# A transformer block on one core: another form of the last chunk's gate, two blocks joined, marks shared with ScalarE, expert weights in pieces

### Which function is being tuned?

```python
x = x + xattn(layernorm(x), ctx)      # 64 batches x 32 queries x 256; 257 keys of width 192; 16 heads of 16
x = x + attn(layernorm(x))            # hp = tanh(x @ W); scores = hp @ proj; masked softmax over earlier rows (64 of them)
                                      # out = tanh(concat(x, context) @ concat_w.T + concat_b); the first two rows stay as they are
x = x + ffn(layernorm(x))             # 8 experts, the 2 best of each row
# ffn:
gate_logits = x @ Wg.T                # 2048 rows x 8
comb = top-2 of softmax(gate_logits), divided by their sum
for e in range(8):
    a, b = split(x @ W1[e].T + b1[e]) # 256 -> 2 x 512
    out += ((a * sigmoid(b)) @ Wo.T + bo) * comb[..., e]
```

### What was edited?

The last chunk's gate no longer takes normalised rows. `raised` transposes the rows of xb as they are, `weighed` multiplies them with Wg (rows as the stationary operand), and `best(3)` subtracts the rows' mean times the column sums of Wg (`s8`, from a product with ones made once in chunk 0). The factor 1/std is positive and doesn't alter the order; it is multiplied into the differences (`gs`, `gl`) before the softmax. The last chunk is still normalised for the experts, all of it on ScalarE, as chunk 2 now is. Ranks, marks and list of the last chunk move into the first block; `gs` and `gl` come behind them. Of the column marks A16, half of those of chunks 2 and 3 are made on ScalarE (`columns`: Abs, then Relu of one minus it). Experts 6 and 7 and the biases are loaded in pieces at earlier points where their places come free. The experts' and the last phase's code is otherwise as before.

```diff
--- before.py
+++ after.py
         def by_vector(c):
 
-            return 3 if c == 3 else 2
+            return 2 * (c < 2)
+
+        yv_done = (0, 2, 4, 4, 4)
+        yn_done = (0, 2, 4, 8, 12)
...
             for k in range(2):
                 t.wait_ge(u_ab, 2 * c + k + 1)
+                if (c, k) in ((2, 0), (3, 1)):
+                    t.wait_ge(u_as, c - 1)
                 for j in range(4 * k, 4 * k + 4):
                     mm = t.matmul(pI[:, 0:128], Bv[:, j, :], A16[:, j, :], start=(c == 0 and j == 0),
                                   stop=(c == 3 and j == 7), skip_group_check=True)
...
-            link(v.tensor_copy(rf[:, :, :, :], rq[:, :, :, :]))
+            v.tensor_copy(rf[:, c % 2, :, :, :], rq[:, :, :, :]).then_inc(u_rf, 1)
+            v.wait_ge(u_rf, c + 1)
...
         def marks(v, c):
 
             if c:
                 v.wait_ge(u_iv, c)
             for k in range(2):
-                v.tensor_tensor(Bv[:, 4 * k:4 * k + 4, :].rearrange("p j (e t) -> p j e t", t=16),
-                                oht[:, k, :, :].unsqueeze(3).broadcast_to([128, 4, E, 16]),
-                                T16[:, 4 * k:4 * k + 4, :].unsqueeze(2).broadcast_to([128, 4, E, 16]), ALU.mult)
-                v.tensor_tensor(A16[:, 4 * k:4 * k + 4, :], i16[:, :].unsqueeze(1).broadcast_to([128, 4, 128]),
-                                rf[:, 0, k, :].unsqueeze(2).broadcast_to([128, 4, 128]), ALU.is_equal).then_inc(u_ab, 1)
+                mine = c < 2 or (c == 3) != (k == 1)
+                ins = v.tensor_tensor(Bv[:, 4 * k:4 * k + 4, :].rearrange("p j (e t) -> p j e t", t=16),
+                                      oht[:, c % 2, k, :, :].unsqueeze(3).broadcast_to([128, 4, E, 16]),
+                                      T16[:, 4 * k:4 * k + 4, :].unsqueeze(2).broadcast_to([128, 4, E, 16]), ALU.mult)
+                if mine:
+                    ins = v.tensor_tensor(A16[:, 4 * k:4 * k + 4, :], i16[:, :].unsqueeze(1).broadcast_to([128, 4, 128]),
+                                          rf[:, c % 2, 0, k, :].unsqueeze(2).broadcast_to([128, 4, 128]), ALU.is_equal)
+                ins.then_inc(u_ab, 1)
+
+        def columns(a, c, k):
+
+            for j in range(4 * k, 4 * k + 4):
+                a.activation(A16[:, j, :], i16[:, :], ACT.Abs, scale=-1.0, bias=rf[:, c % 2, 0, k, j - 4 * k:j - 4 * k + 1]
+                             ).then_inc(u_aa, 1)
+            a.wait_ge(u_aa, 4 * (c - 1))
+            a.activation(A16[:, 4 * k:4 * k + 4, :], A16[:, 4 * k:4 * k + 4, :], ACT.Relu, scale=-1.0,
+                         bias=cst[:, C_ONE:C_ONE + 1]).then_inc(u_as, 1)
+
+        area(158, 167)
+        xh = put("xh", [128, 2, 2, 128], F32R)
+        xl = put("xl", [128, 2, 2, 128], F32R)
+        WoT = put("WoT", [128, 4, C])
+        area(199, 207.75)
+        sg = put("sg", [128, 2, 512])
+        gg = put("gg", [128, 2, 512])
...
@@ -1059,16 +1142,33 @@
                     load_expert(e)
                 for e in range(5, E):
                     load_bias(e)
+                def load_piece(e, first, last):
+                    sp.dma_start(W1[:, 4096 * e + first:4096 * e + last].bitcast(F32),
+                                 w1_d[e].rearrange("p a k n -> p (a k n)")[:, first:last]).then_inc(w_r, 16)
+
                 sp.wait_ge(u_y, 8)
                 load_expert(5)
-                for c in range(3):
-                    store_y(c)
+                load_piece(6, 0, 512)
+                load_piece(6, 3584, 4096)
+                store_y(0)
+                sp.wait_ge(u_t, 8)
+                sp.wait_ge(u_b2, 4)
+                load_bias(1)
+                store_y(1)
+                sp.wait_ge(u_o, 6)
+                load_piece(7, 0, 1024)
+                load_piece(7, 2048, 3072)
+                sp.wait_ge(u_h, 8)
+                load_piece(6, 512, 1536)
+                sp.wait_ge(u_sc, 4)
+                load_bias(0)
+                store_y(2)
                 sp.wait_ge(u_o, 8)
-                load_expert(6)
-                load_expert(7)
+                load_piece(6, 1536, 3584)
+                load_piece(7, 1024, 2048)
+                load_piece(7, 3072, 4096)
                 store_y(3)
-                sp.wait_ge(u_b2, 4)
-                for e in range(5):
+                for e in range(2, 5):
                     load_bias(e)
...
+                def raised():
+                    for p in range(2):
+                        b = take("t3", 3, p)
+                        t.wait_ge(u_x3, 6 + p + 1)
+                        for h in range(2):
+                            for jj in range(2):
+                                o = 256 * h + 128 * jj
+                                mm = t.transpose(b[:, o:o + 128], xb[:, 12 + 2 * p + jj, 128 * h:128 * h + 128], ident)
+                        mm.then_inc(f_t, 1)
+
+                def weighed():
+                    b = take("g", 3)
+                    for p in range(2):
+                        t.wait_ge(f_hi, 6 + p + 1)
+                        for jj in range(2):
+                            o = E * (2 * p + jj)
+                            for h in range(2):
+                                x = 256 * h + 128 * jj
+                                mm = t.matmul(b[:, o:o + E], gh[:, p, x:x + 128], WgT[:, h, 0:E],
+                                              start=(h == 0), stop=(h == 1), skip_group_check=True)
+                    mm.then_inc(f_gm, 1)
+
...
                                           start=(h == 0), stop=(h == 1), skip_group_check=True)
@@ -1199,6 +1316,10 @@
                 def turned_back(c):
 
                     t.wait_ge(f_gc, c + 1)
+                    if c == 0:
+                        for h in range(2):
+                            t.matmul(bank("g", 0)[:, 256:256 + E], cst[:, C_ONE:C_ONE + 128], WgT[:, h, 0:E],
+                                     start=(h == 0), stop=(h == 1), skip_group_check=True)
                     t.transpose(bank("g", c)[:, 128:256], gc[:, :], ident).then_inc(f_g, 1)
...
                     if k == 5:
                         take("idle")
-                        t.wait_ge(u_z, 8)
                         busy(2)
-                        t.wait_ge(f_mv, 16)
+                        raised()
                         busy(1)
-                        rank(t, 2, take("r", 2))
-                    if 0 <= k - 2 < 4:
+                        weighed()
+                    if 0 <= k - 2 < 3:
                         lifted(k - 2)
                     if 0 <= c < 4:
                         crossed(c)
-                    if 0 <= k - 2 < 4:
+                    if 0 <= k - 2 < 3:
                         gated(k - 2)
                     if 0 <= c < 4:
                         mixed(c)
-                    if 0 <= k - 2 < 4:
+                    if 0 <= k - 2 < 3:
                         turned_back(k - 2)
+                rank(t, 2, take("r", 2))
+                rank(t, 3, take("r", 3))
+                busy(2)
                 slots(t, 2)
+                busy(1)
+                slots(t, 3)
+                busy(1)
+                b = take("inv")
+                t.wait_ge(r_sel, 2)
+                t.matmul(b[:, 0:40], iT[:, :], sel[:, :], start=True, stop=True).then_inc(r_i, 1)
+                busy(2)
...
                     v.wait_ge(f_r, 3 * c + 2)
-                    for j in range(by_vector(c)):
+                    for j in range(2):
                         n = 4 * c + j
                         v.tensor_scalar(yn[:, j, :], xb[:, n, :], mv[:, n, 0:1], rs[:, n:n + 1],
                                         ALU.subtract, ALU.mult).then_inc(f_yv, 1)
-
-                def gate_in():
-
-                    v.wait_ge(f_t, 8)
-                    v.wait_ge(f_gm, 3)
-                    v.tensor_copy(gh[:, 1, :], bank("t3", 3, 1)[:, :]).then_inc(f_hv, 1)
...
                 def best(c):
                     k = slice(4 * c, 4 * c + 4)
-                    v.wait_ge(f_g, c + 1)
-                    v.tensor_copy(gl[:, k, :], bank("g", c)[:, 128:256].rearrange("p (n e) -> p n e", e=32)[:, :, 0:E]
-                                  ).then_inc(f_gl, 1)
+                    if c == 3:
+                        link(v.tensor_tensor(um[:, :, :], bc(mv[:, k, 0]), s8[:, :].unsqueeze(1)
+                                             .broadcast_to([128, 4, E]), ALU.mult))
+                        v.wait_ge(f_gm, 4)
+                        v.tensor_tensor(gl[:, k, :], bank("g", 3)[:, 0:4 * E].rearrange("p (n e) -> p n e", e=E),
+                                        um[:, :, :], ALU.subtract).then_inc(f_gl, 1)
+                    else:
+                        v.wait_ge(f_g, c + 1)
+                    if c == 0:
+                        link(v.tensor_copy(s8[:, :], bank("g", 0)[:, 256:256 + E]))
+                    if c < 3:
+                        v.tensor_copy(gl[:, k, :], bank("g", c)[:, 128:256].rearrange("p (n e) -> p n e", e=32)[:, :, 0:E]
```

(153 more changed lines are left out.)

14 lines of the change are left out of this document (removed).

### Where does the old version spend its time?

How to read it: one execution, slowest core, us unless ns; L and a number is a source line. 1 busy time by engine, 2 the same in 40 slices (tenths; PEclk the granted TensorE clock), 3 DMA queues, 4 the chain that set the end, 5 groups by cost and what they waited for, 6 DMA issues and landing times. The chain is left out here.

```text
span 624.0 us, 21700 instructions
## 1 busy us (share of the span) xinstructions
PE 597.4 (96%) x8364; PEld 485.3 (78%) x8364; DVE 460.8 (74%) x1081; ACT 335.8 (54%) x735; POOL 323.6 (52%) x474
## 2 busy tenths in 40 slices
PE   8999999999999999999999999996999999998786
PEld 3788878888788887888886788873678888874565
DVE  3687877888678886777776766999699977773453
ACT  3677868878688876877775246531223333321121
POOL 3457858787677786688963221110433333306661
PEclk9999999999999999999999999996999999999889
DMA  8624543766355846964400994129434334435774
GB/s 236 162 66 112 169 157 120 237 179 205 110 183 162 215 141 188 220 215 132 138 3 3 374 409 165 35 80 392 144 128 144 128 127 131 136 106 157 212 205 119
DMA packets 65204, 102.10 MB, mean 164 GB/s; under 512 B 15408, under 2 KB 42096, under 8 KB 64080
## 3 DMA queue, kind: packets, MB, share of 16 engines
q1 hardware_dynamic: 59808, 86.42, 42.8%
q0 software_dynamic: 4432, 13.50, 8.0%
q10 hardware_dynamic: 864, 0.79, 0.6%
HBM read 69.42 MB, written 31.26 MB: 161 GB/s over the span
## 5 line engine op out<-in xcount | busy, mean ns | idle before, releaser
L537 DVE TENSOR_SCALAR Pm<-scores 128x514 f32<-128x514 f32 x128 | 88.1, 688 | 57.0 <-PE scores L750 56.9
L653 ACT ACTIVATE Pm<-Pm,nm 128x257 f32<-128x257 f32 x256 | 116.2, 507 | 2.5 <-DVE nm L542 2.5
L542 DVE TENSOR_REDUCE nm<-Pm 128x2 f32<-128x514 f32 x128 | 87.5, 684 | 2.2
L1621 POOL DMA_INDIRECT Xg<-y_d,inv x39 | 37.2, 954 | 87.1 <-PE scores L1807 70.6
L648 ACT ACTIVATE PT<-bank 128x512 f32<-128x512 f32 x64 | 38.3, 599 | 74.5 <-PE bank L761 74.5
L731 PE MATMUL bank<-hA,wH 128*128 128x258 f32 x256 | 75.3, 305 | 0.1
L738 PE MATMUL bank<-wH,hA 128*128 128x256 f32 x256 | 74.3, 301 | 0.5 <-DVE PT L549 0.5
L761 PE MATMUL bank<-cst,Pm 128*128 128x128 f32 x512 | 70.0, 279 | 0.0
L731 PE MATMUL bank<-hA,wL 128*128 128x258 f32 x256 | 69.2, 281 | 0.0
L738 PE MATMUL bank<-wL,hA 128*128 128x256 f32 x256 | 68.9, 281 | 0.0
L1822 PE MATMUL bank<-W,xh 128*128 x208 | 66.7, 401 | 1.1 <-DVE xl L1729 1.1
(11 more groups left out here) (261 smaller groups left out, 1432.7 us busy)
## 6 DMA issues: line engine op xcount, KB each, us to landing
w_d<-whl SPq DMA_DIRECT2D x64, 256.0 KB, 3.5
W<-w_d SPq DMA_DIRECT2D x8, 2048.0 KB, 15.5
g_d<-gg SPq DMA_DIRECT2D x39, 256.0 KB
wst<-in_W1T SPq DMA_DIRECT2D x32, 256.0 KB, 3.4
cx<-in_ctxT SPq DMA_DIRECT2D x31, 258.0 KB, 2.9
cx<-in_ctxT SPq DMA_DIRECT2D x62, 129.0 KB, 3.5
bb<-in_b SPq DMA_DIRECT2D x8, 512.0 KB, 12.6
xb<-in_x SPq DMA_DIRECT2D x4, 512.0 KB, 4.7
```

Of the source, the lines that this page charges most:

```text
L537: v.tensor_scalar(Pm[:, i % 2, 2 * p:2 * p + 2, :], S4[:, 2 * p:2 * p + 2, 0:NK], -CLAMP, CLAMP, ALU.max, ALU.min).then_inc(s_cl, 1)
L542: v.tensor_reduce(nm[:, i % 2, 2 * p:2 * p + 2], Pm[:, i % 2, 2 * p:2 * p + 2, :], AX.X, ALU.max, negate=True).then_inc(s_nm, 1)
L653: a.activation(Pm[:, i % 2, g, :], Pm[:, i % 2, g, :], ACT.Exp, bias=nm[:, i % 2, g:g + 1]).then_inc(s_ex, 1)
L1621: g.indirect_dma_start(out=Xg[:, i % 3, :], out_offset=None, in_=y_d, in_offset=bass.IndirectOffsetOnAxis(ap=inv[:, i:i + 1], axis=0)).the ...
```

### How fast was the old version?

| | |
|---|---|
| timed runs | 624.68, 625.48, 625.68 us |
| profiled execution | 625.93 us, its span 624.0 us |
| busy over the span | TensorE 96%, VectorE 74%, ScalarE 54%, GpSimd 52% |
| first real product of the experts | 443.78 us |
| 412 to 430 us: TensorE, VectorE, ScalarE busy | 14.27, 17.22, 4.97 of 18.00 us |
| 430 to 447 us: TensorE, VectorE, ScalarE busy | 13.96, 12.13, 3.10 of 17.00 us |
| granted TensorE clock, 421 to 424, 424 to 427, 427 to 433, 433 to 436, 436 to 439 us | 1.00, 0.63, 0.50, 0.66, 1.00 |
| DMA share, 400 to 412, 412 to 430, 430 to 447 us | 0.06, 0.70, 0.70 |

### What did the forecast say?

VectorE was taken to bound the stretch before the experts, TensorE the experts. 3.7 us leave, 0.25 is added, a 2.4 us wait leaves iT 1.0 us earlier; likeliest gain 1.5 us, 624.0 us, range 621.5 to 626.5.

### Faster or slower?

The edit hardly moved the run time (-0.49%).

The changed kernel takes 623.38 us (median of 20 runs, 621.63 to 624.75) against 625.81 us for the kernel before (20 runs, 624.68 to 629.01). The ratio is 0.9951, 95% interval 0.9940 to 0.9962, so 3.1 us of 625.8, between 2.4 and 3.8. The ratio is taken over all runs and is not the quotient of the two medians, which lie 2.4 us apart. The profiled execution took 622.1 us, its span 620.3 us.

A forecast was written before the change was run, and what follows sets the result against it.

The forecast's parts named there:

- That VectorE bounds this stage, and the list of what leaves it: From self-attention's end to the first expert block VectorE works almost without a gap; 3.7 us leave it, 0.25 is added.
- That the new gate makes VectorE wait 2.4 us: Last chunk's gate: 32 loads at 0.12 us, 3.8 us, end near 425.9; VectorE, ready at 423.5, waits some 2.4 us.
- the chance that loads overlap better: In the last chunk's new gate, loads overlapping better than taken would let up to 3.4 us come.
- That the moved and added operations behind the list stay hidden under the fillers: Behind iT, two moved and two added operations, some 0.9 us, and the seam stay hidden under five fillers of 4.37 us.
- That the norms moved to ScalarE end as TensorE becomes free: In the chunk before the last, the norms moved to ScalarE end as TensorE becomes free; no size given.
- That the weights stay off the path: Expert weights were not waited for before and, coming earlier, stay off the path; no size given.
- quieter memory for the gathers: Weights coming earlier leave memory quieter for the gathers; no size given.
- The clock as the way to the slow side: If granted clock 0.5 lasts through the fillers ahead of the experts, they take 8.7 us, not 4.37; time about 628.5 us.

### Why was the prediction right in direction and range, and where it missed?

The forecast was 624.0 us, a gain of 1.5 us, range 621.5 to 626.5, faster at 0.52. Measured were 623.38 us and a ratio of 0.9951, a gain of 3.1 us (2.4 to 3.8): the side and the range were right, and the gain was about twice the one forecast.

**The main cause.** All places are counted from the last sum of the self-attention of chunk 0. VectorE's way from the last sum of the self-attention to the transposed row list (iT) went from 19.17 to 15.98 us, 3.19 less; a new product in chunk 0 gave 0.6 back ahead of it; the rest, 2.57 us at iT, arrived as 2.54 us at the first product of the experts and 2.49 us at the start of the last phase. It arrived only because the weights of experts 6 and 7 and the biases were loaded earlier. With the loads put back to their late places alone, the same chain gave iT at the same time but the kernel took 626.72 us, ratio 1.0019.

**That VectorE bounds this stage, and the list of what leaves it**: right. Three norms, a gate copy, two marks, the seam and two small operations were summed to 3.7 us. The traces have 0.97 + 0.60 + 1.20 + 0.82 (the last from VectorE's last operation on the last chunk's choice, which ended at 431.01 us, to the first reading of its ranks at 431.83 in the kernel before), less 0.18 for the product with the means and 0.34 of waiting, which is 3.07 of the measured 3.19. In the changed kernel the bound is shared: from 418.57 to 424.17 us the chain of waits runs through TensorE, and VectorE is only 0.34 us ahead of it.

**That the new gate makes VectorE wait 2.4 us**: the step that failed. I counted sixteen products of two loads each, 32 loads at 0.12 us, 3.8 us. The loops make eight products, two tile pairs by two tiles by two halves of the width. The trace has 16 loads in 1.70 us, 0.106 us each, and VectorE waited 0.34 us. The price of a load was sound, its number double. With 16 loads at 0.12 us the same sum gives a wait of 0.5 us and 2.9 us at the experts, where with 32 it gave 1.0. (The forecast of 1.5 us stood half a microsecond above its own sum, with no more reason than the chance that loads overlap better.) That 2.9 lies so near the 2.54 us of the traces is in part luck, as the next paragraph takes 0.6 off again.
The Trainium skill, "TensorE: Matmul & The Clock Gate", section "LDWEIGHTS (loading the stationary operand)", gives the time of a load as its columns divided by 1.2, in nanoseconds, whatever the number of rows. For 128 columns that is an estimate of 107 ns from the page; this trace agrees, with 106 ns.

**What the sum left out**: the column sums of Wg, a term put at nothing. They stand in chunk 0 and looked free. They put 0.36 us on TensorE and one waited copy on VectorE, and the last sum of the self-attention came 45.14 us after chunk 0's, against 44.52; without them it was 44.51 to 44.52 in three more kernels, one of which had all else of the change but the new gate. So a one-off product early in a bound stage cost 0.6 us.

**That the moved and added operations behind the list stay hidden under the fillers** (the products between list and experts whose output nobody reads): missed. The first transposes followed the fillers at 439.43 us, but VectorE worked through to 440.58, and its first subtraction for the experts started then; in the kernel before it had waited 0.86 us for ScalarE there. It costs little: from the first transposes to the first product it is 1.75 us, before 1.53. From iT to the first product the two kernels are level, 6.77 and 6.74 us, because the transposes come 0.19 us sooner behind iT.

**That the norms moved to ScalarE end as TensorE becomes free**: right. Chunk 2's ended at 413.97 us, and their transposes had begun on TensorE at 413.90 without a gap behind its other products.

**That the weights stay off the path**: half right. The forecast named quieter memory for the gathers but gave it no price. Before, the first transposes followed the fillers without a wait for a gather, so late loads showed no cost. Once the list came 2.6 us earlier, the gathers would have met the loads of the biases and of WoT. With the short chain and late loads the second gather took 5.32 us where it takes 2.66 with early ones, TensorE idled 2.1 and 0.6 us, its clock fell to 0.50, the first group of experts ran at 1.2 GHz, and the last phase began 5.2 us later. Three more fillers in that gap kept the clock at 1.00 and brought the last phase 2.8 us forward in the trace: 2.4 us for the wait, 2.8 for the clock. The times say less: 1.0019 (1.0000 to 1.0037) went to 1.0001 (0.9983 to 1.0018), which is not clear of noise. In a kernel with the old gate, all marks on VectorE and the blocks joined, early loads moved the ratio only from 1.0000 to 0.9981, within noise too, against 1.0019 to 0.9951 with the short chain.
The Trainium skill, "Trainium Kernel Development and Optimization", section "Key Constraints", says that DMAs issued from the sync, scalar and GpSimd queues share the same 16 DMA engines and interleave. The doubled gather at a DMA share of 1.01, against one of 0.16, agrees.

**The clock as the way to the slow side**: real, but not met here. The changed kernel had 1.00 from 433 us on. With the marks alone put back on VectorE the list came 1.17 us later, TensorE was busy for 1.96 of the 3 us ahead of it (2.69 in the changed kernel), the clock stayed at 0.50 to 439 us, and the five fillers took 6.3 us in place of 4.38. That trace is of the slowest of twelve executions, 630.75 us. The median was 625.95 us, ratio 0.9990 (0.9971 to 1.0010), with four executions at 623.6 to 624.0 us, so most of the gain is lost in the median. Whether the clock was low in the quick executions too is not shown, as only the slowest one has a trace.

**Which part earned what.** The parts don't add up. Put back one at a time, the marks cost 1.2 us at the list and 3.7 at the experts, the gate 1.6 us (624.29 us), the loads nothing at the list and 2.6 at the experts; joining the blocks alone was worth 0.35 us and no measurable time. Of the gate's 1.6 us only 0.42 is the balance of the operations that come and go. Another 1.0 are two waits of VectorE: 0.46 us for the last chunk's ranks, which stand behind a mark product that waited 1.53 us for ScalarE, and 0.54 us for the last marks' product, behind fillers at the low clock. With the old gate and all marks on VectorE the same waits are 0.20 and 0.16 us (0.21 us and none with early loads), so 0.6 to 0.8 of the 1.0 comes from the old gate and ScalarE's marks standing together. The traces of the marks and of the gate are each of the slowest execution of their kernel. What stays open is 0.6 us between the shift of 2.5 us in the traces and the ratio's 3.1; 2.5 is inside its interval, and the medians differ by 2.4.

### What carries over to other kernels?

Before pricing a new group of products, unroll its loops and count the instructions; the price per load was right here and the count was double. When a chain is shortened, look at what its successor was about to collide with: transfers that nobody waited for at the old time may be waited for at the new one, so move them with it and test the two in all four combinations. And look for a gap on TensorE just ahead of a dense stage: here it cost twice in the trace, 2.4 us as the gap and 2.8 as the clock behind it, and three fillers in the gap got the 2.8 back.

### What did the runs show of the hardware that was not expected?

- A gather of 128 rows of 1 KB took 5.32 us from issue to landing beside plain loads at a DMA share of 1.01. At a share of 0.16 the transposes that need it began 2.66 us after its issue.
- With late loads an idle of 2.1 us plus 0.6 us on TensorE, just ahead of the experts, was followed by a clock of 0.50 through the first group: 5.06 us for 11 products against 3.03 for 12 where three more fillers stood in the gap.
- Everything up to chunk 3's last sum repeats to 0.03 us between kernels with equal code, counted from chunk 0's, while the last phase varied from 57.8 to 63.0 us over eight profiled runs. Differences of a microsecond ahead of it are better read from the trace than from the time.
